# Graph layers on one core: gathers of 127 rows instead of 128, in turns of 6 groups

**Profiler page.** How to read it: one execution, slowest core, us unless ns; L and a number is a source line. 1 busy time by engine, 2 the same in 40 slices (tenths; PEclk the granted TensorE clock), 3 DMA queues, 4 the chain that set the end, 5 groups by cost and what they waited for, 6 DMA issues and landing times.

```text
span 3986.2 us, 40689 instructions
## 1 busy us (share of the span) xinstructions
PE 2041.6 (51%) x10593; PEld 1713.1 (43%) x10594; DVE 887.8 (22%) x1904; ACT 818.3 (21%) x925; POOL 2952.1 (74%) x3134
## 2 busy tenths in 40 slices
PE   2544444444444444445455555654655555565565
PEld 1323333333333333333355555654545555465454
DVE  2212122122212221222212121222122122212222
ACT  0101011011101110111133232332323333322232
POOL 6777777777777777777577777777777777777775
PEclk9666666666666666566555566565655655655565
DMA  8222222222222222222132222222322322222232
GB/s 139 66 53 62 53 62 62 55 60 62 59 56 62 62 62 53 62 57 67 30 82 69 69 73 69 73 69 69 78 69 69 78 71 72 69 73 73 63 79 55
DMA packets 269079, 265.99 MB, mean 67 GB/s; under 512 B 161939, under 2 KB 172691, under 8 KB 269067
## 3 DMA queue, kind: packets, MB, share of 16 engines
q0 software_dynamic: 100032, 102.63, 13.3%
q1 hardware_dynamic: 128968, 135.74, 12.0%
q10 hardware_dynamic: 40067, 27.49, 2.9%
HBM read 246.21 MB, written 12.87 MB: 65 GB/s over the span
## 4 chain that ended last, share of the span: by engine, by line
POOL 62%; issue 22%; PE 5%; DMA 3%; DVE 2%; ACT 2%; ACTq 2%; DVEq 1%; POOLq 1%; SPq 0%
POOL gat L360 62%; PE z_ps L562 2%; PE sum_ps L501 1%; PE z_ps L508 1%; DMA idx<-in_src 1%; ACTq L397 1%; DMA gat<-A_dram,idx 1%; DMA sum<-zeros 1%; DVE hT L758 1%; ACT L454 1%; ACT attr L454 0%; ACT attr L457 0%; DVE x_b L689 0%; DVE stats L676 0%; POOLq L264 0%
## 5 line engine op out<-in xcount | busy, mean ns | idle before, releaser
L360 POOL DMA_INDIRECT gat<-A_dram,idx x1563 | 1474.8, 944 | 524.0 <-issue 500.9
L360 POOL DMA_INDIRECT gat<-in_x,idx x1563 | 1476.3, 945 | 488.2 <-issue 475.7
L501 PE MATMUL sum_ps<-hot,msg 128*64 128x96 f32 (+1 forms) x6272 | 1009.8, 347 | 1470.0 <-ACT msg L417 1469.9
L501 PEld LDWEIGHTS sum_ps<-hot,msg 128*64 128x64 f32 (+1 forms) x6272 | 908.2, 211 | 1696.3 <-ACT msg L417 1671.4
L417 ACT ACTIVATE msg<-gat 128x512 f32<-128x512 f32 x392 | 244.9, 628 | 2290.4 <-DVE gat L699 1251.3
L562 PE MATMUL z_ps<-B_win,attr 97*128 97x64 f32 x3136 | 581.4, 366 | 197.0 <-ACT attr L457 196.3
L562 PEld LDWEIGHTS z_ps<-B_win,attr 97*128 97x128 f32 x3136 | 568.9, 281 | 211.9 <-issue 187.6
L742 DVE TENSOR_TENSOR gat<-z_ps,gat 128x512 f32<-128x512 f32 x196 | 135.6, 692 | 1246.3 <-DMA gat<-A_dram,idx 1084.8
L647 DVE TENSOR_TENSOR hot<-dst_rel,wide_ps 128x768 f32<-128x768 f32 x392 | 368.8, 947 | 101.8 <-issue 75.8
L699 DVE TENSOR_TENSOR gat<-z_ps,gat 128x512 f32<-128x512 f32 x196 | 135.6, 692 | 1136.9 <-DMA gat<-in_x,idx 1093.6
L517 PE MATMUL z_ps<-attr,ident 128*128 128x512 f32 x392 | 312.0, 904 | 30.4 <-issue 30.3
(11 more groups left out here) (67 smaller groups left out, 424.9 us busy)
## 6 DMA issues: line engine op xcount, KB each, us to landing
attr<-in_dst_row SPq DMA_DIRECT2D x196, 384.0 KB, 3.4
attr<-in_ea SPq DMA_DIRECT2D x196, 256.0 KB, 2.6
gat<-in_x,idx POOLq DMA_INDIRECT x1563
gat<-A_dram,idx POOLq DMA_INDIRECT x1563
idx<-in_src SPq DMA_DIRECT2D x392, 4.0 KB
B_win<-B_dram SPq DMA_DIRECT2D x196, 24.0 KB, 1.7
sum<-zeros ACTq DMA_DIRECT2D x1, 3209.4 KB
sum<-zeros ACTq DMA_DIRECT2D x1, 3160.0 KB
```

The source lines that it names most:

```text
L360: pool.indirect_dma_start(out=gat[:, u, j * D:(j + 1) * D], out_offset=None, in_=table[:, :], in_offset=bass.IndirectOffsetOnAxis(ap=idx[: ...
L501: mm = pe.matmul(sum_ps[u % 2][0:rows, 0:WIN], msg[:, u, j, 0:rows], hot[:, u, j, :], start=(j == 0), stop=(j == TILES - 1))
```

**Old kernel.**

- median of 2 runs: 3990.46 us (3989.1 to 3991.82)
- profiled execution, its own time: 3988.05 us
- span of the profiled execution: 3986.2 us
- busy GpSimd (POOL): 2952.1 us, 74%
- busy TensorE matmul (PE) / weight load (PEld): 2041.6 us, 51% / 1713.1 us, 43%
- busy VectorE (DVE) / ScalarE (ACT): 887.8 us, 22% / 818.3 us, 21%
- chain that ended last: POOL 62%, issue 22%, PE 5%, DMA 3%
- DMA: 265.99 MB, mean 67 GB/s

**Reference program.**

```python
msg = relu(x[src] + edge_attr)                              # layer 0
agg = segment_sum(msg, dst, N)
x = layernorm(x + relu(((1 + eps) * x + agg) @ W.T + b))

m = relu(concat([x[src], x[dst], e]) @ W1 + b1) @ W2 + b2   # layer 1
x = layernorm(x + segment_sum(m, dst, N))
```

**Change tried.** A tile holds 127 edges, on partitions 0 to 126; partition 127 gets a copy of partition 126's data from the host and takes part in no gather, addition, ReLU or sum. A group is still 8 tiles and a turn 6 groups: 33 turns, 198 groups, of which 196 are full, one has 7 gathers and one a single gather. The remaining operations (the one-hot matrix, the loads, lifting or spreading into PSUM) keep their 128 partitions.

```diff
+ROWS = 127
+GROUP_EDGES = ROWS * TILES
 GROUP = P * TILES
-RING = 7
-TURNS = -(-E // (GROUP * RING))
+RING = 6
+TURNS = -(-E // (GROUP_EDGES * RING))
 GROUPS = TURNS * RING
 E_PAD = GROUPS * GROUP
-LAST_EDGES = E - (GROUPS - 1) * GROUP
-LAST_TILES = -(-LAST_EDGES // P)
+FULL_GROUPS = E // GROUP_EDGES
+LAST_TILES = -(-(E - FULL_GROUPS * GROUP_EDGES) // ROWS)
...
-STEPS = 5
+STEPS = 6
...
                     pool.indirect_dma_start(
-                        out=gat[:, u, j * D:(j + 1) * D], out_offset=None, in_=table[:, :],
-                        in_offset=bass.IndirectOffsetOnAxis(ap=idx[:, u, j:j + 1], axis=0),
+                        out=gat[0:ROWS, u, j * D:(j + 1) * D], out_offset=None, in_=table[:, :],
+                        in_offset=bass.IndirectOffsetOnAxis(ap=idx[0:ROWS, u, j:j + 1], axis=0),
...
-                for u in range(RING - 1):
-                    gather_group(table, m, u, TILES)
-
-                gather_group(table, m, RING - 1, LAST_TILES)
+                for u in range(RING):
+                    group = (TURNS - 1) * RING + u
+                    gather_group(table, m, u, TILES if group < FULL_GROUPS else LAST_TILES if group == FULL_GROUPS else 1)
...
-                act.activation(msg[:, u, :, 0:D], gat[:, u, :].rearrange("p (j d) -> p j d", d=D),
+                act.activation(msg[0:ROWS, u, :, 0:D], gat[0:ROWS, u, :].rearrange("p (j d) -> p j d", d=D),
...
-                    mm = pe.matmul(sum_ps[u % 2][0:rows, 0:WIN], msg[:, u, j, 0:rows], hot[:, u, j, :],
+                    mm = pe.matmul(sum_ps[u % 2][0:rows, 0:WIN], msg[0:ROWS, u, j, 0:rows], hot[0:ROWS, u, j, :],
...
-                    dve.tensor_tensor(gat[:, u, :], z_ps[u % 2][:], gat[:, u, :], ALU.add).then_inc(added[u], 1)
+                    dve.tensor_tensor(gat[0:ROWS, u, :], z_ps[u % 2][0:ROWS], gat[0:ROWS, u, :], ALU.add).then_inc(added[u], 1)
```

More of the change, by code:

```diff
@@ L51 @@
 ZERO_COLS = 790
-STEPS = 5
-assert HALF <= P and N < N_PAD and COLS % ZERO_COLS == 0 and TURNS < 2 ** STEPS and BATCHES <= WIN
+STEPS = 6
+assert GROUPS == 2 * HALF and HALF <= P and FULL_GROUPS >= GROUPS - RING and N < N_PAD and COLS % ZERO_COLS == 0 and TURNS < 2 ** STEPS and BATCHES <= WIN
 def last_user(u, m):
@@ L775, in edges_padded @@
     def edges_padded(a, value=0):
-        a = padded(a, E_PAD, value)
-        last = a[-GROUP:].reshape(TILES, P, *a.shape[1:])
-        a[-GROUP:] = last.swapaxes(0, 1).reshape(GROUP, *a.shape[1:])
-        return a
+        a = padded(a, GROUPS * GROUP_EDGES, value).reshape(GROUPS, ROWS, TILES, *a.shape[1:])
+        a[FULL_GROUPS] = a[FULL_GROUPS].reshape(TILES, ROWS, *a.shape[3:]).swapaxes(0, 1)
+        a = np.concatenate([a] + [a[:, ROWS - 1:]] * (P - ROWS), axis=1)
+        return np.ascontiguousarray(a).reshape(E_PAD, *a.shape[3:])
     def edge_rows(a, value=0):
```

**Outcome.**

| | before | after |
|---|---|---|
| median | 3990.46 us (3989.1 to 3991.82, 2 runs) | 10545.3 us (10544.65 to 10545.94, 2 runs) |
| span of the profiled execution | 3986.2 us | 10542.8 us |
| busy GpSimd | 2952.1 us, 74% | 8032.1 us, 76% |
| gathers | 3,126 | 3,152 |

The account below looks back on a forecast made before the run. The prediction took GpSimd's gathers, issued one after another, to bound the kernel: 3,152 gathers at 1.05 us take 3,310 us, and with 85 us for start, layer change and end that gives 3,395 us, range 2,850 to 4,060.

Parts of the forecast that it names:

- The bound: Whole kernel: GpSimd issues 3,126 gathers one after another, 3,901 us of the 3,986 us span; everything else waits for gathers.
- The small terms: Around the gathers: 26 more gathers cost 32 us at an unchanged price; operations on 127 partitions cost what they did.
- the ring of six: Slots for gathered groups, six instead of seven: still 50 us between uses of a slot, so no cost.
- the price of one gather: GpSimd's gather of 127 rows: with its rows on one engine, about 0.2 us less than 0.944 us.
- the upper bound: Price of a gather on GpSimd: no saving, which gives 4,023 us for the kernel.
- The time of 3,395 us: Whole kernel: 3,152 gathers at 1.05 us of busy time take 3,310 us, with 85 us for the rest.
- A second term: Between GpSimd's gathers: only about 0.3 us of issue before each next one, no further standstill.
- The lower bound of about 2,500 us: TensorE's 5.6 us for each group in the second layer sets the time, with the first layer falling alike.
- The way to slower: DMA: one engine gets the rows of every gather, without rotation, 2.7 us each, about 8,600 us; slower had chance 0.26.

**Why the prediction was wrong.**

**The bound was right.** The prediction said that GpSimd's gathers set the time and that everything else waits for them. The loss of 6,556 us between the two profiles is 5,080 us more busy time in the gathers and 1,476 us more idle time before them, and the span grew by no more than that.

**The small terms were nearly right.** The prediction put 32 us on 26 more gathers and nothing on the ring of six and the 127 partitions elsewhere. With only the gathers set back to 128 rows the changed kernel took 4027.59 us, 1.011 times the time before (1.009 to 1.013), some 45 us.

**The step that failed is the price of one gather.** The prediction took it that most of the 0.944 us of a gather of 128 rows went into serving 16 DMA engines, and that a gather whose rows sit on one engine would cost about 0.2 us less. It costs 1.604 us more: 2.548 us. That 127 cannot be dealt evenly was seen; the sign of what follows was guessed, since no row priced it, and the upper bound that it set, no saving, came from the same guess. The time of 3,395 us was then right arithmetic on a wrong term: at the measured 2.548 us, the 3,152 gathers are busy for 8,031 us alone. A second term was put at nothing: that GpSimd might stand still between gathers, which added 1,476 us. The lower bound of about 2,500 us does not come out of its own terms either, as TensorE's (581 + 505) / 196 = 5.5 us a group would give 2 x 196 x 5.5 + 85, some 2,250 us; the forecast did not rest on it.

The main cause, as the runs show it: a gather costs GpSimd by the longest list among the 16 DMA engines, a list being the rows that one engine is to move. With 127 rows that list has 127 entries and the gather costs 2.548 us; with 128 rows it has 8 and costs 0.944 us. The number of engines that get rows is the largest divisor of the row count up to 16, which sets the share of each, and the price follows the share. The changed kernel, with its gathers set to each of these row counts, measured:

| rows | dealt as | busy GpSimd per gather |
|---|---|---|
| 128 | 16 x 8 | 944 ns |
| 126 | 14 x 9 | 996 ns |
| 122 | 2 x 61 | 1,667 ns |
| 113 | 1 x 113 | 2,362 ns |
| 127 | 1 x 127 | 2,548 ns |

From 61 to 127 that is 13.3 ns for each row of the longest share. 126 rows cost only 52 ns more than 128, and 122 rows, five fewer than 127, cost 0.88 us less than 127. The bytes of the queue fit the same dealing: 127 rows left 7,621 bytes beyond the rows and a constant 64, and 15 idle engines x 127 x 4 bytes are 7,620. That the idle engines' lists are filled up to the same length is read from these bytes and from the packets in the trace (105 of 64 bytes and 15 of 60 in each gather of 127 rows, which is 15 times 508 bytes); both fit for 126, 122 and 113 rows as well. Which engine moved a packet is not in the trace. The Trainium skill, "DMA: Bandwidth & Descriptors", section "Why a DMA increments its semaphore by 16 and not by 1", states the rule of the largest divisor, and that all 16 engines post to the semaphore whatever the shape. The traces agree: the divisors are those of the table, and the constant 64 bytes are 16 packets of 4 in every gather.

**The way to slower was named, with the wrong mechanism.** As the strongest case against itself the prediction named one engine moving the rows of every gather, at 2.7 us a gather, and 8,600 us. The price per gather came near by chance, not from moving: with rows of half the length GpSimd stayed at 2.548 us a gather and the kernel took 10335.79 us. A price for each row moved, whatever its length, is out as well: in the changed kernel a gather that began at 5011.94 us, with all earlier ones landed, was busy until 5014.49, and its first row packet began at 5015.59. What is left is GpSimd's own work before the rows move, which goes by the length of the lists; that this work is the writing of the lists is the reading that fits, though no run shows the writing itself. The Trainium skill, "Perfetto Trace Analysis", section "DMA Instruction — SWDGE (GPSIMD)", says that the end of such an instruction is the end of writing descriptors, not of the transfer. The trace agrees: GpSimd is done after 2.548 us, and a gather lands 6.0 us after its start. Whether the rows go to the engines in rotation no run here shows.

**What remains open is the second part of the loss.** The 1,476 us more of idle time are gaps of 4.02 us in the median, 3.7 us beyond the normal issue time, one in every eight gathers; the 394 gaps come to some 1,490 us. They appear with 127 and 113 rows on one engine and not with 61 on each of two. Each of them ends after all gathers issued have been moved: the queue's last packet ended 1.02 us (median) before GpSimd went on, and none was left in any of the 394. Where landings were read, the end comes some 0.6 us after the last one, and the gaps shrink to 3.49 us with half-length rows, which land earlier. Seven gathers to a group brought a gap after every seventh. Why GpSimd waits for an empty queue there, and not elsewhere, is not shown: the profile names no releaser, and in the changed kernel the gap stands before the eighth gather of a group, with 113 rows after it. Whether it goes by the gathers or the list entries issued, or by the group, stays open.

**What to carry to other kernels.**

The row count of an indirect DMA is a tiling choice with a cliff: here 128 rows cost 0.944 us and 127 cost 2.548 us. Before changing such a count, work out its largest divisor up to 16 and the longest share, and time one gather of that shape. Where an engine issues thousands of them, the busy time of one makes most of the forecast, but not all: here it gave 5,080 us of the loss, and gaps that show only over eight gathers and more gave the other 1,476 us. If a row must be left out of the work, gather a dummy row in its place: with the copy in the 128th partition gathered along, this kernel ran in 4027.59 us instead of 10545.3.

**What was not expected of the hardware.**

- Idle engines were not free: the queue moved 24 MB more than the rows need (126.70 MB against 3,152 x 127 x 256 bytes = 102.5 MB and 0.2 MB of constant parts), in packets of 64 and 60 bytes whose counts fit 127 entries of 4 bytes for each of 15 engines.
- From 8 to 9 rows per engine (128 and 126 rows) a gather rose by 52 ns, four times the 13.3 ns that a further row costs between 61 and 127.
- A gather of 127 rows landed 6.0 us after its issue (median), one of 122 rows 4.0 us, and one of 127 half rows 5.4 to 5.5 us: halving the bytes moved the landing little, shortening the longest share moved it by 2 us.
